# Macaron transformer on one core: an epilogue chain moved three steps forward, and stores and weight loads reordered around the expert stages

**Trace summary.** The page is one execution under the profiler, slowest core; times in us unless marked ns, Lnnn a source line. Parts: engine busy times, 40 slices in busy tenths (PEclk is TensorE's granted clock), DMA queues, the critical chain, the costliest instruction groups (busy, mean ns, idle before and its releaser), DMA issues. The chain is left out here.

```text
span 3164.7 us, 33536 instructions
## 1 busy us (share of the span) xinstructions
PE 2481.2 (78%) x9976; PEld 1178.2 (37%) x9976; DVE 1904.0 (60%) x3089; ACT 1250.9 (40%) x2028; POOL 1385.0 (44%) x795
## 2 busy tenths in 40 slices
PE   5888889898459999956778677686877445999994
PEld 3334344333225555532223222222322123555552
DVE  3777788777243322220789888898988964322224
ACT  1354445555232222222565565555646323222220
POOL 2112222211225555521576665756667622555552
PEclk7899999999669999978889899899988765999997
DMA  4422233330162111122130422314033016311114
GB/s 87 61 40 41 42 50 41 54 48 8 55 241 107 44 44 44 44 89 68 47 104 17 110 59 62 83 43 110 23 82 77 24 60 236 116 44 44 44 44 176
DMA packets 139892, 222.39 MB, mean 70 GB/s; under 512 B 19940, under 2 KB 102756, under 8 KB 135620
## 3 DMA queue, kind: packets, MB, share of 16 engines
q1 hardware_dynamic: 119816, 178.58, 22.1%
q0 software_dynamic: 13632, 37.24, 3.8%
q10 hardware_dynamic: 6272, 4.46, 0.4%
HBM read 117.20 MB, written 44.04 MB: 51 GB/s over the span
## 5 line engine op out<-in xcount | busy, mean ns | idle before, releaser
L1078 DVE TENSOR_TENSOR_SCAN mamba_state<-mamba_decay,mamba_drive 128x512 f32<-128x512 f32 x512 | 596.6, 1206 | 188.6 <-PEq L63 90.3
L926 POOL TENSOR_TENSOR mamba_drive<-mamba_dtx,mamba_b_bc 128x2048 f32<-128x2048 f32 x128 | 579.3, 4530 | 257.9 <-DVE mamba_state L1078 239.9
L1744 PE MATMUL moe_h<-moe_w_all,moe_xs_t 128*128 x1136 | 539.2, 597 | 12.2 <-SPq L1650 12.2
L1005 ACT ACTIVATE mamba_decay<-mamba_dt,mamba_a_neg 128x512 f32<-128x512 f32 x512 | 350.3, 689 | 387.5 <-DVE mamba_state L1078 387.1
L456 DVE TENSOR_REDUCE att_negmax<-att_ring 128x1 f32<-128x512 f32 x512 | 347.8, 687 | 130.5 <-PE att_ring L584 117.5
L404 ACT ACTIVATE att_probs<-att_st 128x512 f32<-128x512 f32 x512 | 289.0, 598 | 235.8 <-PE att_st L609 132.6
L1158 PE MATMUL mamba_ya<-mamba_state,mamba_fold 128*64 128x512 f32 x1024 | 290.9, 698 | 98.1 <-DVE mamba_state L1085 91.6
L1674 POOL TENSOR_TENSOR moe_hid<-moe_up,moe_sil 128x512 f32<-128x512 f32 x142 | 179.0, 1261 | 344.0 <-issue 315.4
L1085 DVE TENSOR_TENSOR mamba_state<-mamba_state,mamba_cb 128x1024 f32<-128x1024 f32 x256 | 304.5, 1194 | 2.8 <-PE mamba_cb L1151 2.7
L1761 PE MATMUL moe_opx<-moe_w_all,moe_hid_t 128*128 x1136 | 282.2, 391 | 2.2 <-ACT moe_hid_t L1694 2.2
L609 PE MATMUL att_st<-att_q,att_k 98*128 98x512 bf16 x512 | 207.9, 410 | 71.7 <-ACT att_probs L404 38.5
(11 more groups left out here) (251 smaller groups left out, 3333.1 us busy)
## 6 DMA issues: line engine op xcount, KB each, us to landing
moe_w_all<-in_w_all SPq DMA_DIRECT2D x16, 1536.0 KB, 14.3
mamba_dt<-mamba_padded SPq DMA_DIRECT2D x32, 512.0 KB, 7.0
mamba_dtx<-mamba_expert_rows SPq DMA_DIRECT2D x32, 512.0 KB, 8.6
mamba_b_bc<-b_rows SPq DMA_DIRECT2D x128, 128.0 KB, 2.9
att_q<-att_part SPq DMA_DIRECT2D x96, 128.0 KB, 4.3
att_k<-att_part SPq DMA_DIRECT2D x96, 128.0 KB, 4.8
moe_b_all<-in_b_all SPq DMA_DIRECT2D x16, 640.0 KB, 15.3
moe_x_rows<-x_rows SPq DMA_DIRECT2D x8, 1024.0 KB, 9.4
```

Source lines behind the costliest of these rows:

```text
L926: nc.gpsimd.tensor_tensor(drive[:, m % 2, :, :], unit_of(source["dtx2"], m), over_blocks(b_bc[:, p % 2, :]), ALU.mult).then_inc(t["drive_r ...
L1005: nc.scalar.activation(decay[:, k % 2, :], source["dt2"][:, m % 2, i, :], ACT.Exp, scale=a_neg[:, m % 2, i, m // 2 % NP:m // 2 % NP + 1]). ...
L1078: nc.vector.tensor_tensor_scan(state[:, n % NSLOT, i, :], decay[:, k % 2, :], drive[:, n % 2, i, :], 0.0, ALU.mult, ALU.add).then_inc(t["s ...
L1744: last = nc.tensor.matmul(out[:, i % 2, :], xs_t[:, i % 2, c, :], w_all[:, bass.ds(e * WE + at + c * HID, HID)], start=(c == 0), stop=(c = ...
```

**Timings so far.**

| what | value |
|---|---|
| median of 3 runs | 3166.21 us (3157.27 to 3166.48) |
| the profiled execution, its own time | 3166.48 us |
| span of the profile | 3164.7 us |
| PE, DVE, ACT, POOL busy | 78%, 60%, 40%, 44% |
| first transfer of x in four successive attention phases, issued at | 281.53, 374.78, 470.69, 562.78 us |
| store of an attention phase, issue to landing, median | 2.9 us |
| granted PE clock in the attention stage (first ten slices of 79 us), tenths of full speed | 7899999999 |
| weights of one expert | 1536 KB and 640 KB, 16 of each in the program |

**Computes.**

```
x = x + 0.5 * ffn(LN(x))        # FFT, product with a complex matrix, inverse FFT: folded into one 256x256 matrix "mix"
x = x + attention(LN(x))        # adds positions, 16 heads of 16, softmax over 512 keys, Wo, layer norm with gamma and beta
x = x + 0.5 * ffn(LN(x))
x = x + 0.5 * moe(LN(x))        # 8 experts, top 2, gated: (x W0) * silu(x W1), then W2; 512 hidden
x = x + mamba(LN(x))            # selective scan, 512 channels, 16 states
x = x + 0.5 * moe(LN(x))
```

**Modification.**

- Attention: the x2 chain is moved three units forward: transposes at units 49 and 50 (were 52 and 53), ScalarE's copies at 50 and 51, the projection at 53, 54, 55 and 57, the additions to the output at 56 and 59 (were 59 and 62). The norm of x2, which the transposes read, stays at units 45, 47 and 48. The transfers of the second half of the heads no longer wait until the maxima of the third head group are placed.
- Routing: the stores of normalised rows go from SyncE's queue to ScalarE's. SyncE issues the weights of experts 0 to 3 right behind its loads.
- Experts: the loads of experts 4 to 7 no longer wait for the first three gathers. The transpose of the second tile is put ahead of the first tile's products.

```diff
--- before.py
+++ after.py
@@ -312,8 +312,6 @@
                         ready, each = (t["hi_ready"], t["mid_ready"], t["lo_ready"]), (1, 1, DC)
                         for c in range(DC):
                             heads = slice(c * (H // DC), (c + 1) * (H // DC))
-                            if core and c:
-                                sp.wait_ge(nm_placed[2], 32)
                             for part in range(3):
                                 for which, (piece, stack) in enumerate(((q_piece, other["q"]), (k_piece, other["k"]))):
                                     if c == 0:
@@ -416,8 +414,8 @@
                             copy_transposed("o", (u - 18) // 3)
                         if ahead and u in (29, 31):
                             copy_transposed("x0", (u - 29) // 2)
-                        if epilogue and u in (53, 54):
-                            copy_transposed("x2", u - 53)
+                        if epilogue and u in (50, 51):
+                            copy_transposed("x2", u - 50)
                     if core:
                         copy_outputs(NG - 1)
 
@@ -498,9 +496,9 @@
                             norm_variance("x2")
                         for q in {45: (0,), 47: (1,), 48: (2, 3)}.get(u, ()):
                             norm_apply(yn, y, "x2", q, "norm_ready")
-                        if u in (59, 62):
+                        if u in (56, 59):
                             dve.wait_ge(t["out_base_ready"], 1)
-                            add_projected(out, "mix_last", out, (u - 59) // 3, "out_ready")
+                            add_projected(out, "mix_last", out, (u - 56) // 3, "out_ready")
 
                     def prologue_step(u):
 
@@ -643,11 +641,11 @@
                             transpose_tokens(o_tok, "o", (u - 16) // 4)
                         if u in (23, 24, 25, 26):
                             project(wo, "o", u - 23)
-                        if u in (52, 53):
+                        if u in (49, 50):
                             pe.wait_ge(t["norm_ready"], TT * (1 + ahead))
-                            transpose_tokens(yn, "x2", u - 52)
-                        if u in (55, 56, 57, 59):
-                            project(mix, "x2", (55, 56, 57, 59).index(u))
+                            transpose_tokens(yn, "x2", u - 49)
+                        if u in (53, 54, 55, 57):
+                            project(mix, "x2", (53, 54, 55, 57).index(u))
 
                     def prologue_step(u):
                         if u in (0, 1):
@@ -1415,14 +1413,8 @@
                 if g == 0:
                     for dst, src in small:
                         sp.dma_start(dst, src).then_inc(t["r_loaded"], 16)
-            for g in range(NGROUP):
-                sp.wait_ge(t["act_normed"], len(BY_ACT) * (g + 1))
-                sp.wait_ge(t["pool_normed"], len(BY_POOL) * (g + 1))
-                sp.dma_start(token_major(normed_d[g * GT * P:(g + 1) * GT * P, :]), normed[:, g, :, :]).then_inc(rows_stored[g], 16)
             for e in range(E // 2):
                 load_expert(nc, sp, w, w_all, b_all, big, e)
-            for g in range(NGROUP):
-                sp.wait_ge(rows_stored[g], 16)
 
         @block.gpsimd
         def _(pool):
@@ -1449,6 +1441,11 @@
                         act.wait_ge(t["quad_done"], 1)
                     nc.scalar.copy(x_t[:, j % QUAD, c, :], tp[:, DC * (j % 2) + c, :]).then_inc(t["xt_ready"], 1)
 
+            def store_normed(g):
+                act.wait_ge(t["act_normed"], len(BY_ACT) * (g + 1))
+                act.wait_ge(t["pool_normed"], len(BY_POOL) * (g + 1))
+                act.dma_start(token_major(normed_d[g * GT * P:(g + 1) * GT * P, :]), normed[:, g, :, :]).then_inc(rows_stored[g], 16)
+
             for g in range(NGROUP):
                 act.wait_ge(t["rstd_ready"], 2 * g + 2)
                 for q in BY_ACT:
@@ -1456,6 +1453,7 @@
                                          bias=shift[:, g, q:q + 1]).then_inc(t["act_normed"], 1)
                 if g:
                     take_transposed(2 * g - 2)
+                store_normed(g)
                 if g:
                     take_transposed(2 * g - 1)
             take_transposed(2 * NGROUP - 2)
@@ -1472,6 +1470,8 @@
                     act.wait_ge(t["chunk_done"], c - 1)
                 nc.scalar.activation(in_pair[:, c % 2, 1, :, :].rearrange("p n j -> p (n j)"), in_one[:, c % 2, :, :].rearrange("p n j -> p (n j)"),
                                      ACT.Copy, scale=code_lane[:, c * CH // NT:c * CH // NT + 1]).then_inc(t["lane_ready"], 1)
+            for g in range(NGROUP):
+                act.wait_ge(rows_stored[g], 16)
 
         @block.vector
         def _(dve):
@@ -1641,8 +1641,6 @@
 
         @block.sync
         def _(sp):
-            for i in range(NX - 1):
-                sp.wait_ge(xs_loaded[i], 16)
             for e in range(E // 2, E):
                 load_expert(nc, sp, w, w_all, b_all, big, e)
             for e in range(E):
@@ -1766,7 +1764,7 @@
             was = None
             for i in range(TILES):
                 e = pe.value_load(expert_of[0:1, i:i + 1], min_val=0, max_val=E - 1)
-                if 0 < i < TILES - 1:
+                if i + 1 < TILES:
                     transpose_rows(i + 1)
                 pe.wait_ge(t["xs_t_ready"], i + 1)
 
@@ -1774,8 +1772,6 @@
                 if i >= 2:
                     pe.wait_ge(t["up_ready"], i - 1)
                 up_product(i, e, h1, DC * HID, t["h1_done"])
-                if i == 0:
-                    transpose_rows(1)
                 if i:
                     transpose_hidden(i - 1)
                 up_product(i, e, h0, 0, t["h0_done"])
```

**After the run.** New time over old: 1.0128, so slower.

| | before | after |
|---|---|---|
| median | 3162.49 us (4 runs, 3157.27 to 3166.48) | 3205.27 us (4 runs, 3199.58 to 3209.55) |
| span of the profile | 3164.7 us | 3199.7 us |

The change makes the kernel slower: the ratio is 1.0128, with a 95% interval of 1.0106 to 1.0149, or about 40 us of 3162. The prediction was 3150 us, 16 us faster.

What follows compares the result with a forecast made beforehand. It took attention phase ends and the starts of both expert stages as the path, other edits as 0. Net 9 us over seven phases plus 7 us over two expert stages made 16 us: 3150 us, between 3134 and 3167.

Steps and rivals of the forecast that it cites:

- the second half of the head copies sent earlier lie behind waits that end later: 0: Attention: sending the second half of the head copies earlier was hidden behind waits that end later, so 0 us gained.
- the stores on ScalarE's queue and the weights loaded earlier: 0: Routing: normalised-row stores on ScalarE's queue and weights loaded earlier lie behind waits that end later, so 0 us.
- 1.3 us in each of seven phases: Attention phases with scores and a store: moving the x2 chain gains 2.3 us, loses about 1 us; 9 us in all.
- a phase end 2.3 us shorter: Attention phase end: the store leaves about 4 us earlier and ScalarE's last copy ends the phase, 2.3 us gained.
- the share of this stall counted as lost, 1 us: Middle of an attention phase: the transpose stalls PE about 2.5 us, about 1 us lost since PE waited for DVE anyway.
- The predicted 9 us: Attention: net gain from the x2 chain, about 1.3 us in each of seven phases with both scores and a store.
- 3.5 us at the start of each expert block: Start of both expert stages: PE waits for gathered rows alone, not SyncE's weight count; net about 3.5 us, twice: 7 us.
- the 2 us that were counted: Expert block start: gathered rows expected 2 us later than 935.95 because of the 8.6 MB of weights moving beside them.
- The way to be slower that was named: Attention: full 2.5 us stall, four phases at 95.9 us (+15 us), no net phase-end gain: 3175 us; slower had chance 0.09.

**Why the prediction was wrong.**

The prediction said 3150 us, 16 us faster than the 3166.21 us then measured for the kernel before. The kernel became about 40 us slower (ratio 1.0128, interval 1.0106 to 1.0149). Two edits that the prediction entered as zero cause it: the early copies of the second half of the heads cost 24 us alone, and the routing part, weights loaded beside stores that ScalarE issues, cost 18 us alone. Both put DMA traffic in front of a transfer or an issue that was on the path.

**The step that failed first: "the second half of the head copies sent earlier lie behind waits that end later: 0".** With this edit alone the kernel took 3180.4 us against 3157.4 (ratio 1.0075), 24 us. The wait that was removed looked like idle ordering. What it did was keep twelve transfers of 128 KB out of the DMA engines while a 4 KB row with the maxima of a head group was placed beside q. With the burst in front, this row took up to 8.9 us to land instead of at most 3.0, and PE stood for it in all seven phases concerned, 16.0 us in sum. The prediction had judged the path by when the copies themselves are needed, and not by what shares the engines with them. With only six of the twelve sent early the row landed within 5.2 us, the wait was gone and the kernel took 3158.0 us against 3157.4: the size of the burst at the moment of the placement is the cause.

The waits are 16 of the 24 us, and the clock doesn't explain the rest. Behind one such stall of 1.7 us the granted clock was 0.76 for 14 us where it had been 1.00, the score matmul first behind it took 0.39 us and the next ones 0.61, and that stretch became 4.3 us longer. But the rest of the phase gave 1.8 back, since the slow stretch that the kernel before has later in this phase became milder (0.96 instead of 0.84): the whole phase had a granted clock of 0.93 instead of 0.94 and was 2.5 us longer. The whole attention stage was 11 to 20 us longer, depending on the profile it is compared with, which is about what PE waited. Where the remaining microseconds of the 24 arise stays open.

The Trainium skill says (DMA: Bandwidth & Descriptors, section "Issuing engines are not separate DMA queues") that transfers started by ScalarE, SyncE or GpSimd run on the same 16 DMA engines and interleave. The trace agrees: ScalarE's 4 KB row, issued by another engine than SyncE's burst, still landed late beside it.

**The second step that failed: "the stores on ScalarE's queue and the weights loaded earlier: 0".** The routing part alone took 3177.7 us against 3157.4 (ratio 1.0058), 18 us, about 10 in each of the two routing blocks. The 8.7 MB of weights (four times 1536 and 640 KB; the prediction wrote 8.6) now run beside the 1 MB stores of normalised rows, whose median landing is 21.9 us, where it is 6.9 with the weights held back. ScalarE's third store then took 10.7 us to be issued (9.4 in the second stage), and ScalarE, which also has to copy the transposed rows for the gate, did nothing in that time: it stood idle for 10.9 us before its next copy, instead of 0.56. The whole chain of the gate and the tables behind it shifted: that is the +10.7 and +9.6 us of the two expert stages. With the same stores still on ScalarE and only the weights held until all rows were normalised, the issue was back to 0.37 us and the kernel at 3156.8 us. So the stores on ScalarE's queue cost nothing by themselves; together with the weight traffic they do. (The early weights with the stores left on SyncE's queue were not run.) The prediction had checked when the data was needed and not what an issue can cost the engine that makes it.

The same page of the Trainium skill says in that section that issuing from several engines saves only the sequencer time of the issue, "which is usually small relative to the DMA itself". Here the issue was 0.37 us in the quiet case, and 10.72 us in the flooded one; the measurement decides, and the second case is what costs.

**The step that was right in its mechanism and wrong in size: "1.3 us in each of seven phases".** Its first term, a phase end 2.3 us shorter, held: in the phase that was read the stretch from ScalarE's last copy to the next phase went from 3.97 to 1.52 us, and with the x2 chain alone moved PE's waits at the seven phase starts fell by 14.0 us, 2.0 each. PE's stall at the moved transpose was 2.6 us in five phases, against 2.5 predicted. The mis-sized term is the share of this stall counted as lost, 1 us, because PE waited for VectorE there anyway. That wait, for VectorE's maximum, did shrink, but only from 9.2 to 5.1 us over the whole stage, while the new stall summed to 15.2. So 14.0 us of gain met 15.2 of stall, and the kernel took 3160.3 us against 3157.4 (ratio 1.0007, interval 0.9989 to 1.0025). The predicted 9 us are 0.3%, which the interval excludes; a loss of up to 8 us it doesn't.

**The step that failed without harm: "3.5 us at the start of each expert block".** The prediction let SyncE issue the weights first and PE wait for the gathered rows alone. PE's wait for SyncE's count of the loaded weights (6.2 us) did vanish. But the weights of experts 4 to 7, issued at the start of the block, came with gathers slower by more than the 2 us that were counted: the first transpose started 4.8 us later after the tables were ready (9.7 instead of 4.9 us), and the second, now ahead of the products, waited another 2.3 us. The first product came 1.4 us later, and from the end of the tables to the Mamba stage, in the first expert stage, it was 453.9 us instead of 454.0. One wait was replaced by another of about the same length.

**The way to be slower that was named** was the full stall of the x2 chain, with all phases as long as the longest one shown, 95.9 us, and at its lower clock: 3175 us. (The granted clock of that phase was 0.93, and 0.94 in its two neighbours.) The stall did come at its full size, but the phase ends gave it back, and moving the chain alone cost no more than 8 us. The two losses above were in no way to be slower that the prediction named.

With the copies of the second half of the heads waiting again for the placed maxima, the weights of experts 0 to 3 held back until all rows were normalised, and everything else of the change kept, the kernel took 3162.0 us against 3157.4 (ratio 1.0011, interval 0.9996 to 1.0025).

**What to carry to other kernels.**

A semaphore wait in front of a burst of transfers may be there to keep the DMA engines clear for something small and urgent. Before removing it, list every transfer in flight over the new time of the burst, with its size and the slack of its reader, whatever queue it is on. And let an engine with work on the path issue large transfers only where the engines are quiet; when a stage is to load early, send the early load in pieces that drain before the next urgent transfer, as half the burst did here, at no cost and no gain.

**What the runs showed of the hardware that was not expected.**

- A 4 KB transfer issued by ScalarE took 8.9 us instead of 1.8 with up to twelve 128 KB transfers of SyncE sent around it, and 5.2 us with six. The Trainium skill (DMA: Bandwidth & Descriptors, section "Queues, rings and completion order") says that a DMA engine takes turns between the queues that have work, packet by packet. Taking turns did not keep this small transfer short here; where in the engines it stood no run shows.
- Issuing a third 1 MB store with two unfinished ones in the same queue held the issuing engine for 10.7, 10.5, 9.5 and 9.4 us in four routing blocks with the weight traffic. Without that traffic the first two landed within 7.8 and 4.4 us, before the third was issued, and its issue took 0.37 us. Whether the weights hold the issue directly or by keeping the earlier stores in flight no run shows.
- Behind a stall of PE of 1.7 us at full clock, the granted clock averaged 0.76 over the next 14 us, and the low stretch that this phase has later without the stall was milder (0.96 instead of 0.84). Over the phase it was 0.93 instead of 0.94.
- With the weights of experts 4 to 7 sent just before and around it, the first gather of an expert block took 7.6 us from its issue to the transpose that reads it, where it took 3.2.
